# Two hot fields served from on-chip tables from tile 2 on instead of from tile 0, with the mirrored outer weights added by DMA

**Profiler page.** How to read it: one execution, slowest core, us unless ns; L and a number is a source line. 1 busy time by engine, 2 the same in 40 slices (tenths; PEclk the granted TensorE clock), 3 DMA queues, 4 the chain that set the end, 5 groups by cost and what they waited for, 6 DMA issues and landing times.

```text
span 640.2 us, 13739 instructions
## 1 busy us (share of the span) xinstructions
PE 599.7 (94%) x3684; PEld 458.8 (72%) x3684; DVE 395.4 (62%) x913; ACT 351.0 (55%) x889; POOL 446.4 (70%) x476
## 2 busy tenths in 40 slices
PE   1785689999999999999999999999999999999997
PEld 1344558788787868778787878778786877868875
DVE  6876765658475656658475665748475665847370
ACT  0686634557374645647364645737464554737561
POOL 6777777777777777777777777777777777777000
PEclk9996899999999999999999999999999999999998
DMA  7963555547363745637373633637373553636030
GB/s 240 404 168 33 65 57 62 67 37 91 29 98 27 98 29 59 68 31 95 28 99 27 95 32 36 90 27 99 27 99 27 71 57 31 95 28 100 6 73 1
DMA packets 56512, 46.54 MB, mean 73 GB/s; under 512 B 11364, under 2 KB 48116, under 8 KB 55669
## 3 DMA queue, kind: packets, MB, share of 16 engines
q0 software_dynamic: 15104, 15.50, 29.5%
q10 hardware_dynamic: 34320, 17.21, 15.4%
q1 hardware_dynamic: 7030, 13.27, 6.1%
HBM read 44.88 MB, written 1.06 MB: 72 GB/s over the span
## 4 chain that ended last, share of the span: by engine, by line
PE 83%; SPq 11%; issue 3%; ACT 2%; DMA 0%; DVE 0%
PE ps_l L342 19%; PE ps_l L322 17%; PE ps_g L376 16%; PE ps_g L315 9%; PE ps_l L330 8%; SPq L242 6%; PE ps_t L293 4%; PE ps_mlp L401 3%; PE ps_mlp L398 2%; SPq L237 2%; SPq L231 2%; ACT gram L507 1%; PE s_bank L300 1%; PE ps_mlp L408 1%; PE ps_mlp L351 1%
## 5 line engine op out<-in xcount | busy, mean ns | idle before, releaser
L275 POOL DMA_INDIRECT emb<-tables,base_and_raw x472 | 446.2, 945 | 146.8 <-issue 142.8
L786 ACT COPY xg<-linT 64x256 f32<-64x256 f32 x256 | 162.5, 635 | 135.9 <-DVE linT L644 132.9
L507 DVE COPY gram<-ps_g 32x64 f32<-32x64 f32 x512 | 136.5, 267 | 42.8 <-PE ps_g L315 36.2
L507 ACT COPY gram<-ps_g 32x64 f32<-32x64 f32 x512 | 137.8, 269 | 33.1 <-PE ps_g L315 18.9
L322 PE MATMUL ps_l<-wz_sb,linT 128*128 128x256 f32 x512 | 125.3, 388 | 0.0
L342 PE MATMUL ps_l<-wpo_sb,rot_pairs 128*128 128x256 f32 (+1 forms) x544 | 124.9, 386 | 0.0
L376 PE MATMUL ps_g<-hot_tab,one_hot 128*128 128x448 bf16 x588 | 115.8, 353 | 0.0
L342 PEld LDWEIGHTS ps_l<-wpo_sb,rot_pairs 128*128 128x128 f32 (+1 forms) x544 | 102.3, 192 | 18.0 <-issue 5.3
L322 PEld LDWEIGHTS ps_l<-wz_sb,linT 128*128 128x128 f32 x512 | 93.2, 192 | 15.4 <-issue 3.4
L376 PEld LDWEIGHTS ps_g<-hot_tab,one_hot 128*128 128x128 bf16 x588 | 57.5, 98 | 50.8
L648 DVE TENSOR_REDUCE s_part<-xg 128x64 f32<-128x512 f32 x64 | 43.6, 681 | 56.8 <-ACT xg L786 56.7
(11 more groups left out here) (83 smaller groups left out, 327.9 us busy)
## 6 DMA issues: line engine op xcount, KB each, us to landing
emb<-tables SPq DMA_DIRECT2D x1024, 0.2 KB
rot_pairs<-s_scratch ACTq DMA_DIRECT2D x15, 544.0 KB
rot_pairs<-s_scratch ACTq DMA_DIRECT2D x15, 512.0 KB
emb<-tables,base_and_raw POOLq DMA_INDIRECT x472, 3.3
hot_raw<-hot_t SPq DMA_DIRECT2D x2, 1568.0 KB, 12.6
wpo_sb<-wpo_a SPq DMA_DIRECT2D x1, 2176.0 KB, 27.1
rot_pairs<-wpo_b SPq DMA_DIRECT2D x1, 2176.0 KB, 32.2
wz_sb<-wz_t SPq DMA_DIRECT2D x1, 2048.0 KB, 19.7
```

The source lines that it names most:

```text
L275: nc.gpsimd.indirect_dma_start(out=emb[:, parity, c, :], out_offset=None, in_=rows, in_offset=bass.IndirectOffsetOnAxis(ap=row_of[:, t * F ...
L507: last = copy(dst, src)
L786: last = nc.scalar.copy(xg[g * E:(g + 1) * E, parity, :, f0:f0 + KQ], src.rearrange("p k b -> p b k"))
```

**Starting point.**

| | before |
|---|---|
| median of 3 runs | 639.6 us |
| profiled execution: time, span | 642.01 us, 640.2 us |
| granted TensorE clock, mean | 0.983 |
| PE / PEld busy | 599.7 us (94%) / 458.8 us (72%) |
| DVE / ACT busy | 395.4 us (62%) / 351.0 us (55%) |
| POOL busy | 446.4 us (70%), 472 gathers |

**Computes.**

```python
def ref(sparse, dense, tables, Wz, bz, Wpi, bpi, Wpo, bpo, B1, W1, b1, W2, b2, W3, b3):
    # B 2048, F 32 fields, V 6250 rows of a table, E 64, D1 256, DD 16, L2 128
    emb = tables[jnp.arange(F)[None, :], sparse]              # a row of each field's table
    Lz = jnp.einsum('bfe,dfe->bd', emb, Wz) + bz
    inner = jnp.einsum('bie,bje->bij', emb, emb)
    Lp_inner = jnp.einsum('bij,dij->bd', inner, Wpi) + bpi
    s = emb.sum(axis=1)
    outer = s[:, :, None] * s[:, None, :]
    Lp_outer = jnp.einsum('bij,dij->bd', outer, Wpo) + bpo
    L1 = Lz + Lp_inner + Lp_outer + B1
    h = jnp.tanh(jnp.concatenate([L1, dense], axis=1) @ W1 + b1)
    h = jnp.tanh(h @ W2 + b2)
    return (h @ W3 + b3)[:, 0]
```

**Patch.** Tiles 0 and 1 fetch all their fields by gathers, the two hot ones with them (32 and 31 gathers by GpSimd instead of 30 and 29). The fp32 hot products, their one-hot matrices and the picks of tiles 0 and 1 are gone; quotients and marks begin with tile 2. The mirrored weights aren't loaded into `rot_pairs` and added by way of PSUM; GpSimd issues two DMAs that add them to `wpo_sb` in place, before its gathers of tile 1. The two loads of the hot tables go from SyncE's queue to ScalarE's, ahead of all else there. In the first step the rotated sums are loaded at their usual place. The row numbers for SyncE's later tiles are worked out in the first step.

```diff
--- before.py
+++ after.py
@@ -112,11 +112,7 @@
         rot_pairs = sb("rot_pairs", [P, 2, NR, TB])
         s_rot = rot_pairs[:, 0]
         pairs = rot_pairs[:, 1]
-        wpo_mirror = rot_pairs[:].rearrange("p a c n -> p (a c n)").rearrange("p (c n) -> p c n", n=D1)
-        EXACT = 2
...
+        COLD_TILES = 2
         l1_rows = sb("l1_rows", [P, D1])
         l1 = sb("l1", [P, DH, TB])
         h1 = sb("h1", [P, DH, TB])
@@ -127,15 +123,12 @@
         ps_g = pb("ps_g", [P, 2, 2 * GQ, P])
         ps_hot = ps_g[:].rearrange("p a m n -> p (a m n)")
         HOT_PS = [ps_hot[:, (n + 1) * 512:(n + 1) * 512 + HC] for n in range(NH)]
-        HOT_PS_1 = [ps_hot[:, n * 512:n * 512 + HC] for n in range(NH)]
         ps_l1 = pb("ps_l1", [P, 4, TB])
         ps_mlp = pb("ps_mlp", [P, 4, TB])
         ps_h2 = ps_mlp[:, DH, :]
         s_bank = pb("s_bank", [P, 4, TB])
         ps_s = s_bank[:, 0, :]
         l1_out = ps_l1[:, 0:DH, :].rearrange("p d n -> p (d n)")
-        ps_sum = [ps_mlp, ps_t]
-        SUM_STEPS = (NR - 1) // 2
         HOT_TMP = [bank[:].rearrange("p c n -> p (c n)")[:, 0:HC] for bank in (ps_l1, ps_mlp, s_bank)]
         HOT_TMP.append(ps_hot[:, 3 * 512:3 * 512 + HC])
         PIECES = NH * C1
...
@@ -204,7 +196,7 @@
         def quarter(t, j):
             return t * NQ + (j + 1)
 
-        HOT_LAST = NT * NH
+        HOT_LAST = (NT - COLD_TILES) * NH
 
         block = ctx.enter_context(nc.Block())
 
@@ -218,13 +210,9 @@
             sp.dma_start(bias_sb[:], bias_cols).then_inc(bias_loaded, DMA_INC)
             sp.dma_start(quot_sb[:], quot_no).then_inc(bias_loaded, DMA_INC)
             sp.dma_start(rest_sb[:], rest_no).then_inc(bias_loaded, DMA_INC)
-            for n in range(NH):
-                sp.dma_start(hot_raw[:, n], hot_t[:, n].rearrange("p (a n) -> p a n", n=HC)).then_inc(
-                    hot_loaded, DMA_INC)
             sp.dma_start(wz_sb[:], wz_t).then_inc(wz_loaded, DMA_INC)
             sp.dma_start(wpi_sb[:], wpi_t).then_inc(wpi_loaded, DMA_INC)
             sp.dma_start(wpo_sb[:], wpo_a).then_inc(wpo_loaded, DMA_INC)
-            sp.dma_start(wpo_mirror, wpo_b).then_inc(wpo_loaded, DMA_INC)
             sp.dma_start(w1_sb[:], w1[0:D1, :].rearrange("(c p) n -> p c n", p=P)).then_inc(mlp_loaded, DMA_INC)
             sp.dma_start(w1_dense[:], w1[D1:, :]).then_inc(mlp_loaded, DMA_INC)
             sp.dma_start(w2_sb[:], w2.rearrange("(c p) n -> p c n", p=P)).then_inc(mlp_loaded, DMA_INC)
@@ -268,10 +256,16 @@
                 parity = t % 2
                 if t < 2:
                     pool.wait_ge(rows_ready, t + 1)
+                if t == 1:
+                    pool.wait_ge(wpo_loaded, DMA_INC)
+                    for lo in range(0, NR - 1, (NR - 1) // 2):
+                        part = slice(lo, lo + (NR - 1) // 2)
+                        nc.gpsimd.dma_start(wpo_sb[:, part, :], wpo_b[:, part, :],
+                                            accum_op=ALU.add).then_inc(wpo_summed, DMA_INC)
                 for j in range(NQ):
                     if t >= 2:
                         pool.wait_ge(transposed, quarter(t - 2, j))
-                    for c in COLD[parity][j]:
+                    for c in COLD[parity][j] + ([c for c in HOT if c // CQ == j] if t < COLD_TILES else []):
                         nc.gpsimd.indirect_dma_start(
                             out=emb[:, parity, c, :], out_offset=None, in_=rows,
                             in_offset=bass.IndirectOffsetOnAxis(ap=row_of[:, t * F + c:t * F + c + 1], axis=0),
@@ -280,12 +274,13 @@
         @block.tensor
         def _(pe):
             def transposes(t, parity, use, j):
-                pe.wait_ge(gathered[parity][j], use * len(COLD[parity][j]) * DMA_INC)
+                extra = sum(c // CQ == j for c in HOT)
+                pe.wait_ge(gathered[parity][j], (use * len(COLD[parity][j]) + extra) * DMA_INC)
                 if any(c // CQ == j for c in BY_SP[parity]):
                     for fetched in sp_gathered:
                         pe.wait_ge(fetched, use * (P // SP_SEMS) * DMA_INC)
-                if j == NQ - 1:
-                    pe.wait_ge(hot_in_emb, (t + 1) * NH)
+                if j == NQ - 1 and not (isinstance(t, int) and t < COLD_TILES):
+                    pe.wait_ge(hot_in_emb, (t + 1 - COLD_TILES) * NH)
                 if not (isinstance(t, int) and t == 0 and j == 0):
                     pe.wait_ge(lin_ready, quarter(t, j - 1))
                 for k in range(KQ):
@@ -304,7 +299,9 @@
             def grams(t, parity, g):
                 if g == 0:
                     pe.wait_ge(spread, quarter(t, NQ - 1))
-                    pe.wait_ge(hot_in_emb, HOT_LAST if isinstance(t, int) and t == NT - 1 else (t + 2) * NH)
+                    if not (isinstance(t, int) and t + 1 < COLD_TILES):
+                        pe.wait_ge(hot_in_emb,
+                                   HOT_LAST if isinstance(t, int) and t == NT - 1 else (t + 2 - COLD_TILES) * NH)
                 if not (isinstance(t, int) and t == 0 and g < 2):
                     pe.wait_ge(gram_lo_moved, quarter(t, g - 2))
                     pe.wait_ge(gram_hi_moved, quarter(t, g - 2))
@@ -352,25 +349,14 @@
                 mm.then_inc(l1_turned, 1)
 
             def spread_quotients(t):
-                pe.wait_ge(quot_ready, t + 1)
+                pe.wait_ge(quot_ready, t + 1 - COLD_TILES)
                 for n in range(NH):
-                    slot = n + NH if isinstance(t, int) and t == 1 else n
-                    mm = nc.tensor.matmul(ps_g[:, 0, slot, :], quot_now[:, n:n + 1].to_broadcast([P, P]),
+                    mm = nc.tensor.matmul(ps_g[:, 0, n, :], quot_now[:, n:n + 1].to_broadcast([P, P]),
                                           id_sb[:], start=True, stop=True)
                 mm.then_inc(quot_spread, 1)
 
-            def fetch_exact(t, n):
-                pe.wait_ge(one_hot_ready, EXACT * NH if t == 1 else n + 1)
-                if t == 1 and n > 0:
-                    pe.wait_ge(hot_in_emb, n)
-                into = HOT_PS[n] if t == 0 else HOT_PS_1[n]
-                for a in range(C1):
-                    mm = nc.tensor.matmul(into, exact_one_hot[t][:, n, a, :], hot_raw[:, n, a, :],
-                                          start=(a == 0), stop=(a == C1 - 1))
-                mm.then_inc(hot_fetched, 1)
-
             def fetch_hot(t, n):
-                pe.wait_ge(one_hot_ready, t * NH + n + 1)
+                pe.wait_ge(one_hot_ready, (t - COLD_TILES) * NH + n + 1)
                 for a in range(C1):
                     for part in range(3):
                         mm = nc.tensor.matmul(HOT_PS[n], one_hot[:, n, a, :], hot_tab[:, n, part, a, :],
@@ -417,8 +403,11 @@
                 b, before, x = t - 1, 1 - parity, t - 2
                 if not first:
                     contract_outer(x)
+                if first:
+                    grams(b, before, 0)
                 sum_halves(b)
-                grams(b, before, 0)
+                if not first:
+                    grams(b, before, 0)
                 grams(b, before, 1)
                 if not first:
                     turn_l1(x)
@@ -428,8 +417,6 @@
                     layer1(x)
                 grams(b, before, 3)
                 contract_linear(b, before, 6, 10)
-                if first:
-                    pe.wait_ge(wpo_summed, SUM_STEPS)
                 transposes(t, parity, use, 0)
                 if not first:
                     layer2(x)
@@ -452,22 +439,14 @@
                 transposes(t, parity, use, 3)
 
             pe.wait_ge(id_loaded, 2 * DMA_INC)
-            spread_quotients(0)
-            spread_quotients(1)
-            pe.wait_ge(hot_loaded, NH * DMA_INC)
-            fetch_exact(0, 0)
-            transposes(0, 0, 1, 0)
-            fetch_exact(0, 1)
-            transposes(0, 0, 1, 1)
-            fetch_exact(1, 0)
-            fetch_exact(1, 1)
-            transposes(0, 0, 1, 2)
-            transposes(0, 0, 1, 3)
+            for j in range(NQ):
+                transposes(0, 0, 1, j)
             pe.wait_ge(wz_loaded, DMA_INC)
             pe.wait_ge(wpi_loaded, DMA_INC)
             pe.wait_ge(mlp_loaded, 6 * DMA_INC)
             pe.wait_ge(hot_split, PIECES)
             step(1, 1, 1, first=True)
+            pe.wait_ge(wpo_summed, 2 * DMA_INC)
             with pe.Fori(0, NT // 2 - 2) as u:
                 step(u * 2 + 2, 0, u + 2)
                 step(u * 2 + 3, 1, u + 2)
@@ -565,14 +544,6 @@
                     take_high(i)
                     take_mid(i - 2)
 
-            def add_mirror(lo, hi):
-                for i in range(lo, hi):
-                    dve.wait_ge(wpo_loaded, 2 * DMA_INC)
-                    dve.wait_ge(mirror_in_psum, i + 1)
-                    both = wpo_sb[:, 2 * i:2 * i + 2, :].rearrange("p c n -> p (c n)")
-                    nc.vector.tensor_tensor(both, both, ps_sum[i % 2][:].rearrange("p c n -> p (c n)"),
```

(81 more changed lines are left out.)

**Estimate beforehand.** TensorE and GpSimd's gathers were taken to bound the loop: GpSimd 5.0 + 2.5 + 0.5 = 8.0 us later, less 6.0 us room, lengthens the span 2.0 us, from 639.6 to about 641.5 us; range 638.8 to 645.

**Effect.** Change in run time: +0.86%.

The changed kernel takes 645.7 us (median of 4 runs, 645.6 to 646.92), the kernel before 639.95 us in the same comparison (639.56 to 641.79). The ratio is 1.0086, with a 95% interval of 1.0069 to 1.0104: slower by 0.9%. One of the ten runs of a kernel further down took 1024.3 us at a granted clock of 0.58 and is left out of its comparison; all other runs agree within 3 us with those of the same kernel.

A forecast was written before the change was run, and what follows sets the result against it.

The forecast's parts named there:

- the late start of GpSimd: Kernel start: hot tables on a second queue beside the index loads may delay GpSimd's start by about 0.5 us.
- the room ahead of TensorE: Tile 15's third quarter: last gather lands at 589.6 us, TensorE turns it at 595.62, leaving 6.0 us.
- what TensorE won at the start is lost in waits: From tile 1's last gather near 88.5 us: TensorE gains at most 4 us, then is tied to GpSimd.
- the four gathers: GpSimd's queue: four more gathers for the hot fields of tiles 0 and 1 cost 5.0 us.
- the two accumulating DMAs: GpSimd's queue: two accumulating transfers without a priced row, estimated at a gather's 1.25 us each, 2.5 us.
- The forecast's other fear: GpSimd's queue: if the 1 MB transfers block the gathers behind them, the kernel takes 645 us.
- the wait for the sums of the mirrored weights: Kernel start, TensorE: the 10.5 us for the mirror sums go away.
- SyncE's rows: Tile 1's last quarter: SyncE's single rows begin perhaps 10 us sooner, with 5.3 MB fewer in its queue.

**Why the direction was right and the size too small.**

The forecast was 641.5 us, slower by 1.9 us, with an upper end of 645; measured were 645.7 us, slower by 5.8 us. The main cause was named, and two terms of its sum were mis-sized: the late start of GpSimd (0.5 us put in, 2.9 us measured) and the room ahead of TensorE (6.0 us put in, 5.0 us measured).

**The cause: GpSimd's gathers set the end.** GpSimd works through 472 gathers at one each 1.25 us without a pause, and in the kernel before they stay only a few microseconds ahead of TensorE. The change puts 10.5 us more in front of them: the gather that completes the third quarter of tile 15, the last tile, leaves at 596.80 us instead of 586.29 us. When eight gathers nobody needs (10.0 us) were added to the kernel before, and nothing else, it took 645.66 us, the changed kernel's 645.7. When the changed kernel was freed of its four extra gathers, its accumulating DMAs and its late start, it took 636.7 us, 3 us less than the kernel before. That kernel leaves out the mirrored weights and the hot fields of two tiles, so it shows what GpSimd's delay hides, and isn't a kernel to use. So the work that left TensorE and VectorE, with the earlier rows of SyncE, is worth about 3 us where GpSimd isn't delayed, and the delay takes it back and more. The forecast said this too: what TensorE won at the start is lost in waits. TensorE turned tile 1's last quarter 2.4 us sooner (90.21 against 92.59), and the end is 5.8 us later.

**Right: the four gathers.** 4 x 1.25 = 5.0 us were put in; without them the quarter was turned 5.1 us earlier and the kernel took 641.5 us (4.2 us less in the median, 5.1 us in the profiled execution).

**Nearly right: the two accumulating DMAs.** 2.5 us were put in by the price of gathers. The interval between the gathers around them is 3.16 us instead of 1.25, so they cost GpSimd 1.91 us, and 0.17 us more on the two gathers behind. The forecast's other fear was that they block the gathers behind them, for a time of 645 us. The data were held back: the gather issued at 49.21 us, right behind them, had not landed before 60.1 us, 10.9 us after its issue, where the median gather takes 3.3. But GpSimd went on issuing, and TensorE turned that quarter only at 70.58 us, without a wait for a gather. So the blocking was there and cost nothing at the end; that the time came out near 645 us has other reasons.

**Mis-sized: GpSimd's start, 0.5 us put in, 2.9 us measured.** The first gather waits for row numbers, and these for a DMA of 32 KB. Issued at 0.72 us in both kernels, it landed after 1.8 us before and after 4.7 us with 3.1 MB of hot tables issued at 0.75 us on ScalarE's queue; the first gather went from 3.57 to 6.49 us. With the tables issued only after the row numbers the first gather was back at 3.66 us, and the kernel took 644.05 us. The Trainium skill says it in "DMA: Bandwidth & Descriptors", section "Issuing engines are not separate DMA queues": DMAs of the different issuing engines run on the same 16 DMA engines and interleave. By that rule a load on another queue isn't out of the way of the one that matters, and the trace agrees: 4.7 us against 1.8 us. The forecast had the collision, with 0.5 us that no row gave, and so with a sixth of its size.

**Mis-sized: the room, 6.0 us put in, 5.0 us measured.** The room is the time from the landing of the quarter's last gather to TensorE's turn of that quarter. It was read from one execution of the kernel before, whose time (642.0 us) was 2.4 us over the median (639.6 us), while the forecast was built on the median. In that execution the first outer contraction (34 matmuls, for tile 0) took 9.39 us. TensorE had been busy for only 0.60 us between 90 and 92 us; from 92 to 98 us the granted clock, by stretches of 2 us, was 0.79, 0.50 and 0.86, so it stood at its lower level (0.50, 1.2 GHz) for part of the contraction. The last small matmuls took 1.16 and 0.58 us. In an execution of 639.4 us the same three took 7.70, 0.71 and 0.38 us, and the contraction began 0.3 us sooner: 2.0 us less ahead of the quarter in question and 0.65 us less behind it, which is the whole difference of the two executions. So TensorE reached the quarter at 593.6 us, not 595.6, and the gathers had that much less room. In the other direction, the room was reckoned with the median landing of 3.3 us, where the gather that TensorE waited for landed in 2.44 us.

**A line misread.** The forecast also took 10.5 us as the wait for the sums of the mirrored weights. The line adds TensorE's matmuls and its weight loads, which stood still in the same stretch; the matmuls waited 5.0 us. And SyncE's rows began 7.8 us sooner (17.57 against 25.33 us), not 10. Neither was a term of the sum.

**The sum again.** GpSimd later: 2.9 (start) + 5.0 (gathers) + 1.9 (accumulating DMAs) + 0.2 (the two gathers behind) + 0.5 (interval 1.2498 instead of 1.2487 us, 470 times) = 10.5 us. Against the execution of 639.4 us, from which the room of 5.0 us is read, the gather leaves 10.7 us later (596.80 against 586.11), and 10.7 - 5.0 = 5.7 us; measured are 5.8 us. Of the forecast's shortfall of 3.9 us, 2.7 us are GpSimd's delay (10.7 instead of 8.0) and 1.0 us is the room (5.0 instead of 6.0).

**Left open.** The gathers' interval differs between executions by 0.0025 us (1.2487 to 1.2512), which over 470 gathers is 1.2 us, and in three kernels made from the changed one, one gather at 83 to 85 us took 0.4 us more. This explains 0.7 us of the 1.1 us that the late tables failed to give back, and 1.4 us by which the last gathers were later than before in the kernel with all costs gone. What sets it wasn't tried. The accumulating DMAs weren't taken away alone; their price is read from the trace. What makes TensorE's clock fall in one execution of a kernel and not in another wasn't tried either.

**What to carry to other kernels.**

Where a queue runs without a pause at nearly the pace of the engine it feeds, find the last point where the two meet and count the room there; every microsecond put ahead of that queue, at the very start of the kernel too, is a microsecond at the end once the room is used up (here 10.7 us less 5.0), whatever the other engines gain. A large load on an idle queue isn't free when a small one that starts everything is on its way (here 4.7 us to landing against 1.8): let it wait for the small one. And compare the profiled execution's time with the median before a slack is read from it: here it was 2.4 us over, most of it in two stretches at the lower clock, and the one ahead of the meeting point made the room look larger.

**What was not expected of the hardware.**

Two DMAs that accumulate 1 MB each into SBUF cost GpSimd about as much to issue as two gathers: 1.91 us for both, where a gather keeps it busy for 0.94 us, and the gathers issued behind them came 1.37 and 1.30 us apart before the interval was 1.25 again. Their data take longer. In the kernel with the tables after the row numbers they landed 9.0 and 13.5 us after their issue:

```profile
DMA to landing us min/median/max: 9.0/11.2/13.5
```

The gathers issued behind them landed only from about then on. In that kernel the first of them was issued at 46.11 us, and its quarter has no landing event before 57.0 us. In the changed kernel it was issued at 49.21 us, and there is none before 60.1 us. Of the 128 events of the quarter 7 and 12 are missing from the traces, fewer than the 16 of one gather, so it hadn't landed before then in either. In the changed kernel the quarter's last event is at 64.2 us, and TensorE came for it only at 70.58 us:

```profile
70.58 0.60 PE L288 MATMUL ps_t<-id_sb,emb 128*128 128x128 f32 x4
```

TensorE's matmuls took much longer than usual where the granted clock of the record says 1.00. In the changed kernel the first Gram products after 50 us with little work took 2.08 us for 16 (a median of 417 ns each), later ones 1.16 us for 16 (272 ns each):

```profile
54.55 2.08 PE L312 MATMUL ps_g<-xg 64*128 64x128 f32 x16 [3.54 <-ACT xg L738]
...
64.28 1.16 PE L312 MATMUL ps_g<-xg 64*128 64x128 f32 x16
...
L312 PE MATMUL ps_g<-xg x32: 417/417/579, 54.6 to 59.3; 64*128 64x128 f32 x32
...
L312 PE MATMUL ps_g<-xg x32: 272/272/373, 64.3 to 68.5; 64*128 64x128 f32 x32
...
55.00:60.00 5.00, 5.00 (x37) 4.43 (x36) 3.14 (x12) 1.74 (x7) 3.78 (x5) 1.00 0.99 212
```

The last line is the table by stretches, 55 to 60 us: busy times of the engines, then the granted clock, 1.00. Why they were slower isn't shown. A slow stretch after little work is to be read from the durations of equal matmuls, not from the granted clock alone.
